# Four products on zeros at the head of TensorE's list in an eight-core attention and feed-forward kernel

## Chip, cores, metric

The kernel runs on all eight cores of one Trainium2 chip: two dies, with cores 0 to 3 on one and 4 to 7 on the other. The cores never speak to each other. The metric is the device time in microseconds of the slowest core, so one late core sets it. Times inside the kernel are counted from that core's own first instruction.

## What is computed

```python
x = L0_attn_x                                        # 4 x 1024 x 128, f32
# stage 1: single-head causal attention, 128 wide, with a residual and a layer norm
x = layernorm(x + softmax(causal(Q K^T / sqrt(128))) V)      # Q, K, V = x W^T + b
# stage 2: six layers, each with shifted tokens
for i in range(6):
    x = attn_layer(shift(x), Wqkv[i], ...) + x       # 16 heads of 64, window 32, l2 norm, rotary
    x = ffn_layer(shift(x), ln, W1[i], W2[i], ...) + x       # layer norm, 2 x 341 wide, gelu gate
x = layernorm(x_stage1 + x)
```

## The kernel before

Each of the four sequences is cut in two halves, and each core computes 640 tokens of one half: five tiles of 128 tokens. Stage 1 holds keys and values for up to 1,024 tokens. In stage 2 the six layers and the five tiles give 30 tile steps, which follow each other as a hand-written list of calls on every engine. The last part is a layer norm over the five tiles and three stores.

Work is ordered by hand. Each engine has its own list, and semaphores tie the lists together: `eng.wait_ge(signal, n)` holds an engine until the count is reached, and everything behind it in that engine's list waits as well.

The head of the program, which the change touches, runs like this:

- **SyncE** issues four first loads (`xin`, the transposed input; `wst`, the stage 1 weights; `bst`, the biases; `ident`), which count on `first_loaded`. Six others count on `loaded`, and then the weights of layer 0 are issued (`raw` pieces, `rot`, `wo`, the feed-forward weights).
- **GpSimd** fills constants and clears `kpad`, `vsb` and `vbd`, and later splits the layer 0 weights in a high and a low part (`split`, line 338), behind ScalarE's rounding (`round_up`, line 331).
- **TensorE** waits for `first_loaded` and makes the projections of stage 1 (line 593): six f32 products, five of 512 columns and one of 128. It then transposes V in eight pieces (line 596), waits for `loaded`, and goes on to scores (lines 559 to 565), transposed probabilities (line 573), values (line 583) and transposed results (line 589). An f32 product of 512 columns is two weight loads and two matmuls in the profile.
- **ScalarE** waits for `first_loaded`, then for each projection, and moves it out of PSUM with the bias (line 895). The function table that it needs is loaded ahead of the first. After these it copies V (line 898), rounds the first weight pieces (line 331) and makes the exponentials (line 884).
- **VectorE** waits for `loaded` before it does anything. Its first work is the row maximum of the scores (line 1153).

The first products of stage 2 are those of line 646 to 648, and the output projection of a tile is line 716. `on` is a buffer of 128 x 1024 f32 in SBUF; stage 1 uses its first 256 columns (`z1`). PSUM bank 7 is first written in stage 1 by the transposes of line 596.

Of the kernel before, what the change touches and what calls it, by code (L numbers as in the profile page):

```python
# [24 lines left out]
P = 128  # L25
# [31 lines left out]
def build(nc, t):  # L57
    ctx = ExitStack()
    with ctx:
        def sb(name, shape, dt=F32):  # L60
            return ctx.enter_context(nc.sbuf_tensor(name, shape, dt))

        def sem(name):
            return ctx.enter_context(nc.semaphore(name))

        ps = ctx.enter_context(nc.psum_tensor("ps", [P, 8, 512], F32))
# [46 lines left out]
        on = sb("on", [P, INNER])  # L113
# [24 lines left out]
        p1 = [t1[:, 0, :], t1[:, 1, :]]  # L138
        pt1 = [prob[:, :].rearrange("p (k c) -> p k c", k=KEYS), pT]
        xin = t2[:, 0, :]  # L140
        z1 = on[:, 0:2 * DIM].rearrange("p (u c) -> p u c", u=2)
        m1 = sb("m1", [P, 2])
        nm1 = sb("nm1", [P, 2])
# [202 lines left out]


        first_loaded, loaded = sem("first_loaded"), sem("loaded")
        pads = sem("pads")
        s1_proj, s1_projsb, s1_vt, s1_v = (sem(n) for n in ("s1_proj", "s1_projsb", "s1_vt", "s1_v"))  # L350
        s1_s, s1_mr, s1_m, s1_exp = (sem(n) for n in ("s1_s", "s1_mr", "s1_m", "s1_exp"))
        s1_pt, s1_ptsb, s1_pv, s1_rl = (sem(n) for n in ("s1_pt", "s1_ptsb", "s1_pv", "s1_rl"))
# [24 lines left out]
        with nc.Block() as block:  # L377
# [169 lines left out]
            def _(pe):  # L547
# [38 lines left out]
                def turn_x(qt):  # L586
                    pe.wait_ge(s1_xn, qt + 1)
                    after(pe, s1_xtsb, qt)
                    nc.tensor.transpose(ps[:, 7, 0:P], xn1[:, qt % 2, :], ident[:, :]).then_inc(s1_xt, 1)

                pe.wait_ge(first_loaded, FIRST_LOADED)
                for r, c, w, bank in PROJ:
                    nc.tensor.matmul(ps[:, bank, 0:w], wst[:, r, :], xin[:, c:c + w], start=True, stop=True).then_inc(s1_proj, 1)
# [553 lines left out]
            def _(dve):  # L1147
                def maxima(qt):
                    u, n = qt % 2, keys_of(qt) * P
                    dve.wait_ge(s1_s, qt + 1)  # L1150
                    if qt >= 2:
                        dve.wait_ge(s1_exp, qt - 1)
                    nc.vector.tensor_reduce(m1[:, u:u + 1], banks(2 * u, 2)[:, 0:n], AX.X, ALU.max).then_inc(s1_mr, 1)
                    dve.wait_ge(s1_mr, qt + 1)
                    nc.vector.tensor_scalar_mul(nm1[:, u:u + 1], m1[:, u:u + 1], -SCALE1).then_inc(s1_m, 1)
# [22 lines left out]
                def norm(qt):  # L1178
# [4 lines left out]
                    nc.vector.tensor_scalar(xn1[:, u, :], z1[:, u, :], ag1[:, u, 0:1], rs1[:, u:u + 1],  # L1183
                                            ALU.subtract, ALU.mult).then_inc(s1_xn, 1)

                dve.wait_ge(loaded, LOADED)
                maxima(0)
                maxima(1)
# [400 lines left out]
```

## Time and profile before

| | us |
|---|---|
| median of three runs | 622.73 |
| lowest and highest of these | 622.13 and 622.94 |
| the profiled execution's own time | 622.78 |
| its span on the slowest core, core 0 | 621.0 |
| spans of the other seven cores | 617.1 to 619.5 |

The span runs from a core's first to its last instruction; the execution's own time holds 1.8 us more around it. On core 0, TensorE's matmuls are busy 568.1 us (91% of the span), VectorE 506.8, GpSimd 467.4 and ScalarE 413.5. The granted clock is the share of TensorE's full 2.4 GHz that the records of the trace show; 0.50 is 1.2 GHz.

### The profile page before, as it was taken

What the parts mean: (1) busy time and instruction counts of PE and PEld (TensorE: products, weight loads), DVE (VectorE), ACT (ScalarE), POOL (GpSimd) and SP (SyncE); (2) the same over time, 40 slices, a digit from 0 to 9 for tenths busy, and PEclk for the clock granted to TensorE, in tenths of its full rate; (3) what the DMA queues carried; (4) which work ended last, traced back from release to release, by engine and by line L of the source; (5) the groups of instructions that cost most, each with busy time, mean ns of one, the idle gap of its engine ahead of it and who ended that gap; (6) DMA issues with size and microseconds to landing.
All of it is one profiled execution on the core that took longest, in us unless ns stands there. A gap on an engine that the chain in (4) does not pass through costs nothing.

```text
span 621.0 us, 17685 instructions; the slowest of 8 cores (617.1 to 621.0 us)
## 1 busy us (share of the span) xinstructions
PE 568.1 (91%) x6675; PEld 468.6 (75%) x6675; DVE 506.8 (82%) x872; ACT 413.5 (67%) x696; POOL 467.4 (75%) x234
## 2 busy tenths in 40 slices
PE   5955899999999999999999999999999989999984
PEld 2654678878788888788787888788887768787873
DVE  0757799899898899898798998798988888998454
ACT  3612576877777768677858678767687847676741
POOL 7446898887788877888876988877898787777411
PEclk9967999999999999999999999999999999999996
DMA  8320434334333354433344343243333213223200
GB/s 230 97 86 13 107 88 104 91 89 132 89 92 91 80 117 104 102 94 93 81 114 119 93 103 78 73 123 109 89 98 82 52 40 74 79 69 82 70 2 21
DMA packets 34590, 55.09 MB, mean 89 GB/s; under 512 B 9806, under 2 KB 14156, under 8 KB 34508
## 3 DMA queue, kind: packets, MB, share of 16 engines
q1 hardware_dynamic: 31258, 50.45, 32.2%
q10 hardware_dynamic: 3250, 3.52, 2.0%
q8 instruction: 55, 0.90, 0.7%
q14 instruction: 27, 0.22, 0.1%
HBM read 22.14 MB, written 0.33 MB: 36 GB/s over the span
## 4 chain that ended last, share of the span: by engine, by line
PE 45%; POOL 24%; DVE 15%; issue 11%; ACT 3%; DMA 1%; SPq 0%; DVEq 0%; POOLq 0%; ACTq 0%
PE ps L625 10%; POOL rn L476 7%; POOL rn L471 7%; PE ps L686 6%; POOL t L489 5%; PE ps L716 4%; PE ps L646 3%; PE ps L761 3%; DVE t L1236 3%; PE ps L707 3%; PE ps L648 3%; PE ps L647 3%; DVE t L1232 2%; DVE ss L1264 2%; PE ps L750 2%
## 5 line engine op out<-in xcount | busy, mean ns | idle before, releaser
L471 POOL TENSOR_TENSOR rn<-ss,half 128x16 f32<-128x16 f32 x30 | 87.3, 2910 | 19.3 <-DVE ss L1273 17.9
L476 POOL TENSOR_TENSOR rn<-ss,half 128x16 f32<-128x16 f32 x30 | 87.1, 2904 | 13.7 <-DVE ss L1277 13.7
L1232 DVE TENSOR_TENSOR t<-ps,rot 128x1024 f32<-128x1024 f32 x60 | 73.1, 1219 | 17.9 <-ACT sq L952 13.6
L480 POOL TENSOR_TENSOR t<-t 128x1024 f32<-128x1024 f32 x30 | 73.0, 2433 | 12.8 <-DVE t L1236 12.7
L484 POOL TENSOR_TENSOR t<-t 128x1024 f32<-128x1024 f32 x30 | 71.1, 2371 | 13.2 <-DVE t L1236 13.0
L1236 DVE TENSOR_TENSOR t<-ps,rot 128x512 f32<-128x512 f32 x120 | 76.6, 680 | 0.0
L625 PE MATMUL ps<-ident,t 128*128 128x128 f32 x480 | 66.1, 278 | 6.9 <-POOL t L489 5.9
L975 ACT COPY kpad<-ps 64x512 f32<-64x512 f32 x120 | 69.7, 580 | 3.8 <-PE ps L625 1.5
L625 PEld LDWEIGHTS ps<-ident,t 128*128 128x128 f32 x480 | 54.6, 142 | 19.0 <-POOL t L489 10.2
L686 PE MATMUL ps<-kpad,qT 128*32 128x128 f32 x1920 | 64.9, 276 | 0.0
L646 PE MATMUL ps<-wqk_lo,xs_hi 128*128 128x512 f32 x120 | 55.2, 460 | 10.0 <-DVE xs_lo L1213 10.0
L686 PEld LDWEIGHTS ps<-kpad,qT 128*32 128x32 f32 x1920 | 48.8, 110 | 16.4 <-issue 16.4
L489 POOL TENSOR_TENSOR t<-t,rn 128x1024 f32<-128x1024 f32 x30 | 57.1, 1904 | 4.5 <-POOL rn L476 0.4
L707 PE MATMUL ps<-vbd,pT 128*32 128x128 f32 x1920 | 58.6, 274 | 1.8 <-DVE ysh L1346 1.7
L707 PEld LDWEIGHTS ps<-vbd,pT 128*32 128x32 f32 x1920 | 50.9, 110 | 12.1 <-issue 10.7
L716 PEld LDWEIGHTS ps<-oT,wo 128*128 128x128 f32 x480 | 57.9, 192 | 1.3 <-issue 0.6
L716 PE MATMUL ps<-oT,wo 128*128 128x128 f32 x480 | 58.6, 276 | 0.2 <-ACT oT L935 0.2
L935 ACT COPY pT<-ps 128x512 f32<-128x512 f32 x60 | 32.6, 589 | 33.3 <-PE ps L625 33.1
L935 ACT COPY oT<-ps 128x512 f32<-128x512 f32 x60 | 32.5, 589 | 32.2 <-PE ps L625 32.2
L1000 ACT ACTIVATE prob<-ps 128x512 f32<-128x512 f32 x60 | 35.7, 598 | 24.0 <-PE ps L697 23.7
L1287 DVE TENSOR_REDUCE nmax<-ps 128x8 fp32r<-128x512 f32 x60 | 41.2, 686 | 10.0 <-PE ps L686 9.2
L648 PE MATMUL ps<-wqk_hi,xs_hi 128*128 128x512 f32 x120 | 49.0, 409 | 0.0
(133 smaller groups left out, 1428.9 us busy)
## 6 DMA issues: line engine op xcount, KB each, us to landing
vbd<-vsb SPq DMA_DIRECT2D x480, 64.0 KB, 2.0
raw<-in_wqkv SPq DMA_DIRECT2D x18, 512.0 KB, 3.8
rot<-in_rot SPq DMA_DIRECT2D x6, 640.0 KB, 5.2
wo<-in_wo ACTq DMA_DIRECT2D x5, 512.0 KB, 3.5
raw<-in_w SPq DMA_DIRECT2D x6, 341.0 KB, 3.2
qk_sc<-in_qk_sc SPq DMA_DIRECT2D x6, 128.0 KB, 5.6
w<-in_w ACTq DMA_DIRECT2D x5, 128.0 KB
t<-in_xT SPq DMA_DIRECT2D x1, 512.0 KB, 3.2
```

The costliest lines, as they stand in the source:

```text
L471: nc.gpsimd.tensor_tensor(rn[:, T % 2, 1, :], ss[:, T % 2, 1, :], half[:, :], ALU.pow).then_inc(k_norm, 1)
L476: nc.gpsimd.tensor_tensor(rn[:, T % 2, 0, :], ss[:, T % 2, 0, :], half[:, :], ALU.pow).then_inc(q_norm, 1)
L480: nc.gpsimd.tensor_tensor(t1[:, 1, :], t1[:, 1, :], t2[:, 1, :], ALU.add).then_inc(k_added, 1)
L484: nc.gpsimd.tensor_tensor(t1[:, 0, :], t1[:, 0, :], t2[:, 0, :], ALU.add).then_inc(q_added, 1)
L489: nc.gpsimd.tensor_tensor(by_head(t1[:, 0, :]), by_head(t1[:, 0, :]), per_head(rn[:, T % 2, 0, :]), ALU.mult).then_inc(q_ready, 1)
L625: mm = nc.tensor.transpose(ps[:, bank, m * P:(m + 1) * P], src[:, o:o + P], ident[:, :])
L646: nc.tensor.matmul(ps[:, bank, :], xs_hi[:, T % 2, :], lo, start=True, stop=False)
L686: mm = nc.tensor.matmul(ps[w * WIN:(w + 1) * WIN, 4 + j, (m % 4) * P:(m % 4 + 1) * P], qT[:, T % 2, m, w * WIN:(w + 1) * WIN], kpad[:, m, ...
L707: mm = nc.tensor.matmul(ps[w * WIN:(w + 1) * WIN, 4 + m // 4, (m % 4) * P:(m % 4 + 1) * P], pT[:, m, w * WIN:(w + 1) * WIN], vbd[:, T % 2, ...
L716: mm = nc.tensor.matmul(ps[:, 1, 0:P], wo[:, m, :], oT[:, m, :], start=(m == 0), stop=(m == PAIRS - 1))
L1232: nc.vector.tensor_tensor(by_head(t1[:, g, :]), src, cos, ALU.mult).then_inc(done, 1)
L1236: nc.vector.tensor_tensor(by_head(t2[:, g, :])[:, :, e:e + DH // 2], src[:, :, DH // 2 - e:DH - e], sin, ALU.mult).then_inc(done, 1)
```

## The change

The columns 512 to 1023 of `on` get the name `warm`. VectorE's list begins with a `memset` of `warm` to zero, ahead of its wait for `loaded`, and signals `warm_ready`. TensorE's list begins with a wait for that signal and four f32 products of 128 x 128 on 128 x 512, all from `warm` into PSUM bank 7, ahead of its wait for `first_loaded`. Nobody reads their result. Line numbers below the added lines grow by 1 to 5: the projections are line 597 in the changed kernel, and the V transposes line 600.

```diff
+        warm = on[:, 512:1024]
         z1 = on[:, 0:2 * DIM].rearrange("p (u c) -> p u c", u=2)
...
-        pads = sem("pads")
+        pads, warm_ready = sem("pads"), sem("warm_ready")
...
+                pe.wait_ge(warm_ready, 1)
+                for i in range(4):
+                    nc.tensor.matmul(ps[:, 7, :], warm[:, 0:P], warm[:, :], start=True, stop=True)
                 pe.wait_ge(first_loaded, FIRST_LOADED)
                 for r, c, w, bank in PROJ:
                     nc.tensor.matmul(ps[:, bank, 0:w], wst[:, r, :], xin[:, c:c + w], start=True, stop=True).then_inc(s1_proj, 1)
...
+                nc.vector.memset(warm, 0.0).then_inc(warm_ready, 1)
                 dve.wait_ge(loaded, LOADED)
                 maxima(0)
```

On TensorE the head of the program stood like this in the kernel before (`t,gl` are the projections' input and weights):

```order
L593 MATMUL ps<-t,gl 128x512 [waits first_loaded]
L593 MATMUL ps<-t,gl 128x128
L593 MATMUL ps<-t,gl 128x512 x4
L596 MATMUL ps<-ident,t 128x128 [waits s1_projsb]
L596 MATMUL ps<-ident,t 128x128 x7
L559 MATMUL ps<-mask,identb 128x512 [waits loaded]
```

The same place on TensorE in the changed kernel:

```order
L594 MATMUL ps<-on 128x512 [waits warm_ready]
L594 MATMUL ps<-on 128x512 x3
L597 MATMUL ps<-t,gl 128x512 [waits first_loaded]
L597 MATMUL ps<-t,gl 128x128
L597 MATMUL ps<-t,gl 128x512 x4
L600 MATMUL ps<-ident,t 128x128 [waits s1_projsb]
L600 MATMUL ps<-ident,t 128x128 x7
L560 MATMUL ps<-mask,identb 128x512 [waits loaded]
```

Four products stand ahead of the wait for the loads; nothing else has moved on any engine but for the one memset on VectorE.

## Rows read from the trace of the kernel before

**Rows 1.** Cores: core, span in us, mean granted TensorE clock.

```profile
core 0: 621.0 us, clock 0.975
...
core 6: 619.5 us, clock 0.979
```

**Rows 2.** Timeline, core 0, 6 to 16 us: start us, us, engine line op [idle before].

```profile
6.40 7.81 PE L593 MATMUL ps<-t,gl 128*128 128x512 f32 x12 [6.40 <-DMA ident<-in_ident]
...
8.56 1.28 ACT L895 ACT_TABLE_LOAD   x1 [8.56 <-PE ps L593]
...
11.25 0.34 PEld L593 LDWEIGHTS ps<-t,gl 128*128 128x128 f32 x1 [0.52 <-issue]
12.11 0.34 PEld L593 LDWEIGHTS ps<-t,gl 128*128 128x128 f32 x1 [0.52 <-issue]
...
12.76 0.19 PEld L593 LDWEIGHTS ps<-t,gl 128*128 128x128 f32 x1 [0.31 <-issue]
...
14.24 0.69 ACT L895 ACTIVATE t<-ps,vec 128x512 f32<-128x512 f32 x1 [0.17 <-PE ps L593]
...
14.98 1.09 PE L596 MATMUL ps<-ident,t 128*128 128x128 f32 x8 [0.78 <-ACT t L895]
```

**Rows 3.** Timeline, core 5, the same place.

```profile
5.75 6.24 PE L593 MATMUL ps<-t,gl 128*128 128x512 f32 x12 [5.75 <-DMA ident<-in_ident]
...
8.83 0.19 PEld L593 LDWEIGHTS ps<-t,gl 128*128 128x128 f32 x1 [0.45 <-issue]
9.21 2.10 ACT L895 ACTIVATE sq<-ps,vec 128x512 f32<-128x512 f32 x4
9.26 0.19 PEld L593 LDWEIGHTS ps<-t,gl 128*128 128x128 f32 x1 [0.24 <-issue]
...
12.78 1.09 PE L596 MATMUL ps<-ident,t 128*128 128x128 f32 x8 [0.78 <-ACT t L895]
```

**Rows 4.** Timeline, core 0, GpSimd's first fills.

```profile
0.74 0.11 POOL L429 MEMSET half<- 128x16 f32 x1 [0.29 <-POOLq L1569]
...
0.89 3.94 POOL L433 MEMSET kpad<- 128x4608 f32 x1
```

**Rows 5.** DMA issues, core 0, issued from 5 to 6.2 us: KB each, median us to landing.

```profile
mean_w<-in_mean_w SPq DMA_DIRECT2D x1, 64.0 KB, 6.6
...
raw<-in_wqkv SPq DMA_DIRECT2D x1, 512.0 KB, 7.8
```

**Rows 6.** Timeline, core 0, ScalarE's first rounding of weights.

```profile
17.22 1.05 ACT L331 CAST wqk_hi<-raw 128x1024 fp32r<-128x1024 f32 x1
```

**Rows 7.** One line's instructions: ns min/median/max, first and last start; cores 0, 6, 7.

```profile
L716 PE MATMUL ps<-oT,wo x480: 271/276/348, 85.3 to 602.3; 128*128 128x128 f32 x160
...
L646 PE MATMUL ps<-wv_lo,xs_hi x60: 389/399/586, 50.1 to 574.7; 128*128 128x512 f32 x60
...
L596 PE MATMUL ps<-ident,t x8: 272/273/330, 13.7 to 14.5; 128*128 128x128 f32 x8
...
L596 PE MATMUL ps<-ident,t x8: 272/272/329, 14.5 to 15.3; 128*128 128x128 f32 x8
...
L716 PE MATMUL ps<-oT,wo x480: 271/275/347, 82.0 to 599.0; 128*128 128x128 f32 x160
...
L646 PE MATMUL ps<-wv_lo,xs_hi x60: 390/399/585, 46.7 to 571.4; 128*128 128x512 f32 x60
```

**Rows 8.** Windows, core 0, then core 7: busy us (instructions) by engine, PEclk, DMA.

```profile
45.00:48.00 3.00, 3.00 (x8) 2.39 (x8) 0.00 (x0) 1.45 (x3) 0.02 (x1) 0.50 0.00 0
...
45.00:48.00 3.00, 3.00 (x14) 2.28 (x13) 1.44 (x2) 2.45 (x4) 0.00 (x0) 1.00 0.00 0
```

**Rows 9.** Timeline, core 0, 32 to 42 us.

```profile
32.57 3.10 DVE L344 TENSOR_TENSOR rot<-rot,qk_sc 128x1280 f32<-128x1280 f32 x1
...
38.28 3.76 PE L583 MATMUL ps<-oT,prob 128*128 128x128 f32 x16 [4.32 <-DVE on L1169]
```

**Rows 10.** Groups by line and shape, VectorE: count | busy us, mean ns | idle before.

```profile
L344 DVE TENSOR_TENSOR rot<-rot,qk_sc 128x1280 f32<-128x1280 f32 x6 | 10.5, 1749 | 0.0
```

## Prediction, made before the changed kernel ran

> **What bounds the kernel now.** The change touches the first 15 us, so I read the cores' spans first, then the timeline of the head, then how the head's end carries through. The cores do the same work, but their spans run from 617.1 to 621.0 us, and core 0, the slowest, sets the time [rows 1]. So the question is what the change does to the late core, and only then to the mean.
>
> In the head, TensorE waits for the first loads until 6.40 us on core 0 and then makes its six projections in 7.81 us [rows 2]. Two things are to be seen there. At first one weight load follows the last after 0.86 us (11.25, 12.11) and takes 0.34 us; from 12.76 on it takes 0.19. On core 5 the short loads are there at 8.83, and follow each other after 0.43 us [rows 3]. These are the two levels of the clock, 1.2 and 2.4 GHz: a half product of 512 columns is 0.86 or 0.43 us. Core 0 went over to the fast level about 6.1 us after its first matmul (12.5 against 6.40), core 5 about 3.0 us after (8.8 against 5.75). I read these as the two ends for all eight. On both TensorE had stood idle before. What costs time in the head is that these projections are TensorE's first work.
>
> The chain of waits goes on from the last projection through ScalarE's move out of PSUM (14.24, 0.69 us) to the V transposes at 14.98 [rows 2], 12.78 on core 5 [rows 3].
>
> **How a shift in the head carries.** After the first loads the chain of waits goes through no transfer whose start has a fixed time. Those nearest to becoming late: `mean_w`, the last of `loaded`, is issued at 5.4 and lands 6.6 later, at 12.0, where TensorE asks for it after the V transposes. The first `raw` piece is issued at 5.9 and lands 7.8 later, at 13.7 [rows 5]; ScalarE takes it at 17.22 [rows 6], so it has 3.5 us of cover, and the gain below is at most 2.6. The second piece lands later, and is wanted later by about as much. The middle of the program is stiffer still: from the first output projection (85.3 on core 0, 82.0 on core 7) to the last V product of stage 2 (574.7 and 571.4) both take 489.4 us [rows 7]. What is won by 82 us is thus still there at 572.
>
> **Part by part.** *The memset on VectorE.* VectorE has nothing ahead of it and would start with the other engines, near 0.74 [rows 4]. No row shows a VectorE memset. GpSimd's `kpad` fill takes 3.94 us for 4,608 columns, 0.85 ns each, so 0.44 us for 512; VectorE's undisturbed scaling of `rot`, 1.48 us for 1,280 columns (worked out below) [rows 9, 10], gives 0.59. I take 0.6 and a handoff of 0.05: TensorE begins at 1.4. It costs nothing else, as VectorE's first real work is far behind.
>
> *The four products.* At the slow level each is two halves of 0.855, so 1.71 us, and four are 6.83. If all ran slow they would end at 8.23, 1.8 us after core 0's loads have landed. But the clock should rise during them: 3.0 to 6.1 us after the first matmul, as the cores show now, is between 4.4 and 7.5 us. What is left at that moment takes half as long. The end is at (1.4 + 6.83 + rise) / 2, that is at 6.3 for the earliest rise and 7.9 for the latest, 7.1 in the middle.
>
> *The projections* begin at 7.1 in place of 6.40, so 0.7 later, but at the fast level from the start. On core 0 the table load begins 2.16 us after the first projection starts (8.56 against 6.40) [rows 2]; two halves faster by 0.43 make this 1.30. The table load and its handoff take 1.30 (8.56 to 9.86). Then ScalarE is the bound, not TensorE: four moves in one row take 2.10 on core 5 [rows 3], two more at 0.60 make 3.30, while TensorE needs ten halves of 0.43, two small ones of 0.11 and a tail, some 4.9 us, which with the last move of 0.69 is 5.6 and less than 1.30 + 1.30 + 3.30 = 5.9. With 0.05 of handoff the V transposes begin 5.95 after the projections' start: at 13.05, against 14.98 on core 0. That is **-1.9 us**, with ends of -1.1 (projections from 7.9) and -2.6 (from 6.4, as soon as the loads land). A core whose clock rose early gains little or nothing: core 5 is at 12.78 now and would be at 12.3 to 13.8. The metric follows the late cores.
>
> *The second effect* is later. TensorE idles 4.32 us up to 38.28 on core 0 [rows 9], behind VectorE's scaling of `rot`, and the other cores have the same pause. The granted clock falls there, and how it comes back differs: from 45 to 48 us core 0 has 0.50 and gets 8 matmuls done, core 7 has 1.00 and gets 14 [rows 8]. From the V transposes to the first output projection core 0 takes 70.3 us (14.98 to 85.3), core 7 only 67.5 (14.5 to 82.0) [rows 2, 7]. The middle of the two is 68.9. Core 0 is slowest because it had both a late rise and a long stretch here, 1.4 over the middle. The change doesn't touch this stretch, but it redraws it, since the pause meets the clock at another moment. I see no reason for a sign in that. 46.3 us then remain on core 0 after 574.7 [rows 1, 7].
>
> **The sum.** If core 0 keeps its other stretches, its span is 621.0 - 1.9 = 619.1. If it falls back to the middle stretch, it is 617.7, and another core sets the time. Core 6, now 619.5 [rows 1], reaches the transposes at 13.7 [rows 7]; at 13.05 it gains 0.7, to 618.8. So the slowest span is 618.8 or 619.1; I take 619.0. With the 1.8 us around it the time is **620.8 us**, -2.0 against 622.78 of the profiled execution, which lies 0.05 over the median, and so -0.3%.
>
> A page has a rule that could speak against the memset. What rows show: the scaling of `rot` takes 3.10 us while GpSimd splits weights [rows 9], and (10.5 - 3.1) / 5 = 1.48 us in its five other places [rows 10]; so VectorE and GpSimd can hold each other up by whole instructions. The Trainium skill (SBUF — State Buffer, on the shared port pair) says that this needs a VectorE instruction with two SBUF inputs or in a two-port mode. By that rule a memset isn't held, the first rival is void and the sum stays at 620.8; without the rule its price is what stands below.
>
> **Rivals.**
>
> *Slower, the memset is held behind `kpad`.* If GpSimd's fill from 0.89 to 4.83 [rows 4] keeps the memset out, it ends near 5.5, and that is when the four products start. With a rise 3.0 to 6.1 later they end at (5.5 + 6.83 + 10.0) / 2 = 11.2, and the V transposes come at 17.1: 2.1 us later than core 0 now, 624.9. It decides as soon as the memset ends later than about 3 us. For it: the 3.10 us above. Against it: that instruction reads two SBUF operands, a memset none. Chance 0.05.
>
> *Slower, the zeros don't raise the clock.* If products on zeros leave the clock low, all four take 6.83 and end at 8.23 on every core. The projections start 1.8 later, and their rise comes as now after them or at best by 12.5. The transposes come 1 to 1.8 us later: 623.8 to 624.6. No row has a product on zeros alone. Chance 0.09.
>
> *No change.* The gain in the head is there on the mean, but the slowest core loses it between 34 and 82 us, where the stretches differ by up to 2.8 us (70.3 against 67.5), or at the end. The late core of the new draw would have a good head and a bad stretch, for example 13.9 + 70.3 + 489.4 + 46.3 = 619.9, and 621.7 as the time. 0.24.
>
> *More than forecast.* Head and stretch both fall well for all eight: about 618.0 and 619.8. Part of the faster case, 0.15.
>
> **How the numbers follow.** The forecast has 0.47 and its better variant 0.15, together 0.62. The no-change rival has 0.24, mostly at 621.6 to 622.7, and the two slower ones 0.14. A measurement of this kernel tells about 0.2% (1.25 us) from no change. Faster by more is 0.62, within it 0.24, slower 0.14. The range for 8 in 10 goes from 619.6 (the best draw) to 623.4 (the redrawn stretch at its worst, and the mild end of the zeros rival).
>
> **What would show it.** The memset on VectorE ends near 1.4. Line 594 runs from 1.4 to 6.3-7.9, with the short weight loads in its second half. Line 597 starts at 6.4 to 7.9 on every core with all its loads at 0.19. The V transposes (line 600) begin at 12.3 to 13.9 on all eight, where they were spread from 12.8 to 15.0. The stretch from the first output projection to the last V product is 489.4 again. If line 597 still shows loads of 0.34 us, the rise isn't where I put it; if the transposes are early and the span is not, the stretch from 34 to 82 us took it back.

## The result and the profile after

| | before | changed |
|---|---|---|
| median of 12 runs, us | 623.10 | 620.77 |
| lowest and highest, us | 621.98 to 623.67 | 620.18 to 622.89 |
| ratio of the runs, 95% interval | | 0.9975 (0.9967 to 0.9983) |
| spans of the profiled execution, us | 617.1 to 621.0 | 615.6 to 618.8 |
| mean of all eight spans over the executions, us | 619.1 to 619.5 (61 executions) | 617.7 (12) |

The change makes the kernel 0.25% faster. The forecast was 620.8. The line for the mean of the spans is worked out from the spans of every execution; it is less noisy than the slowest core, and I use it beside the ratio below. In some executions of most kernels, the one before included, two to eight cores ran at a mean granted clock of 0.80 to 0.96 and the time was 633 to 701 us; ratios and means of the spans leave these out.

The cores' spans of the changed kernel, beside [rows 1]:

```profile
core 0: 615.6 us, clock 0.985
...
core 4: 618.8 us, clock 0.981
core 5: 618.8 us, clock 0.978
```

The timeline of the head on core 0 (start us, us, engine line op, in brackets what ended the idle time before), which answers to [rows 2]:

```profile
0.89 3.94 POOL L434 MEMSET kpad<- 128x4608 f32 x1
0.92 0.48 DVE L1190 MEMSET on<- 128x512 f32 x1 [0.92 <-PEq L1574]
...
1.46 6.08 PE L594 MATMUL ps<-on 128*128 128x512 f32 x8 [1.46 <-DVE on L1190]
...
5.88 0.34 PEld L594 LDWEIGHTS ps<-on 128*128 128x128 f32 x1 [0.52 <-issue]
...
6.51 0.19 PEld L594 LDWEIGHTS ps<-on 128*128 128x128 f32 x1 [0.29 <-issue]
...
7.37 4.68 PE L597 MATMUL ps<-t,gl 128*128 128x512 f32 x12
...
8.48 1.28 ACT L899 ACT_TABLE_LOAD   x1 [8.48 <-PE ps L597]
...
9.77 2.10 ACT L899 ACTIVATE sq<-ps,vec 128x512 f32<-128x512 f32 x4
...
13.08 1.10 PE L600 MATMUL ps<-ident,t 128*128 128x128 f32 x8 [1.03 <-ACT t L899]
```

The memset runs beside GpSimd's fill and isn't held by it. The weight loads of line 594 (PEld) change from 0.34 us, at 5.88, to 0.19, at 6.51, so the clock goes up to 2.4 GHz during the zeros. The twelve matmuls of the projections then take 4.68 us, where they took 7.81 [rows 2]. They start 0.97 us later and the V transposes come 1.9 us earlier, at 13.08 against 14.98.

On core 5, whose clock had risen early before [rows 3], the same place reads:

```profile
4.80 0.19 PEld L594 LDWEIGHTS ps<-on 128*128 128x128 f32 x1 [0.29 <-issue]
...
6.54 4.78 PE L597 MATMUL ps<-t,gl 128*128 128x512 f32 x12
...
12.37 1.10 PE L600 MATMUL ps<-ident,t 128*128 128x128 f32 x8 [1.04 <-ACT t L899]
```

Here the gain is 0.4 us (12.37 against 12.78). Over the eight cores the V transposes begin at 12.4 to 13.4 us, and the spread of 2.2 us that the head had before is 1.1 us.

### The profile page after: what moved, and what is told of

It is laid out like the page before. It is cut to its first block, busy times and chain, and to the rows that moved or that the text cites. A ratio compares the mean times of both kernels' runs of the same rounds, so it can differ in the third digit from the quotient of the medians.

```text
span 618.8 us, 17702 instructions; the slowest of 8 cores (615.6 to 618.8 us)
## 1 busy us (share of the span) xinstructions
PE 569.8 (92%) x6683; PEld 469.1 (76%) x6683; DVE 506.9 (82%) x873; ACT 413.4 (67%) x696; POOL 467.3 (76%) x234
## 4 chain that ended last, share of the span: by engine, by line
PE 50%; POOL 19%; DVE 16%; issue 10%; ACT 4%; SPq 0%; DMA 0%; ACTq 0%; DVEq 0%; POOLq 0%
PE ps L629 10%; PE ps L690 6%; POOL rn L477 6%; POOL rn L472 5%; PE ps L720 5%; PE ps L711 4%; POOL t L490 4%; PE ps L650 3%; DVE t L1241 3%; PE ps L765 3%; PE ps L652 3%; PE ps L651 3%; DVE t L1237 2%; PE ps L754 2%; DVE ss L1269 2%
## 5 line engine op out<-in xcount | busy, mean ns | idle before, releaser
L481 POOL TENSOR_TENSOR t<-t 128x1024 f32<-128x1024 f32 x30 | 72.9, 2430 | 12.4 <-DVE t L1241 12.2
```

Of the source, the lines that this page charges most:

```text
L481: nc.gpsimd.tensor_tensor(t1[:, 1, :], t1[:, 1, :], t2[:, 1, :], ALU.add).then_inc(k_added, 1)
```

## Experiments

The theory: TensorE's clock is at its low level when the loads land, work ahead of them raises it in time, and what the head gains or loses reaches the end. Rival theories: what was saved is some cost of TensorE's first instructions; something later absorbs a shift of the head; the gain is only a new draw of the stretch from 34 to 82 us, where the clock falls once more. In each diff below, lines with - are the changed kernel's.

### One tiny product in place of four

```diff
-                for i in range(4):
-                    nc.tensor.matmul(ps[:, 7, :], warm[:, 0:P], warm[:, :], start=True, stop=True)
+                nc.tensor.matmul(ps[:, 7, 0:8], warm[:, 0:P], warm[:, 0:8], start=True, stop=True)
```

> The four products are cut to one of 128 x 128 on 128 x 8, so TensorE has its first instruction at 1.45 us but does nearly no work. Clock theory (work ahead of the loads is what raises the clock): line 595 starts as the loads land (5.8 to 6.8 us), with weight loads of 0.34 us at first, and the clock rises 3.0 to 6.1 us after them; the V transposes spread from 12.8 to 15.0 us over the cores and the ratio to the kernel before is 1.000 (0.999 to 1.001). First-use theory (what the four products took away is some cost of TensorE's first instructions): the projections are fast at once and the ratio is 0.9975 or lower, as with all four.

Measured: ratio to the kernel before 1.000 (0.9985 to 1.0014), mean of the spans 618.8 against 619.1 before on the same chip. The timeline of core 2:

```profile
1.45 0.59 PE L593 MATMUL ps<-on 128*128 128x8 f32 x2 [1.45 <-DVE on L1189]
6.65 7.19 PE L596 MATMUL ps<-t,gl 128*128 128x512 f32 x12 [4.60 <-DMA ident<-in_ident]
```

TensorE has had its first instruction, and the projections still take 7.19 us (6.24 to 7.81 on the two cores shown before). The first-use theory falls. The memset and its wait cost nothing that can be measured.

### The head held back, with no products

```diff
-                pe.wait_ge(warm_ready, 1)
-                for i in range(4):
-                    nc.tensor.matmul(ps[:, 7, :], warm[:, 0:P], warm[:, :], start=True, stop=True)
+                pe.wait_ge(warm_ready, 5)
...
-                nc.vector.memset(warm, 0.0).then_inc(warm_ready, 1)
+                for held in (t1[:, :, :].rearrange("p a c -> p (a c)"), qT[:, :, :, :].rearrange("p a m c -> p (a m c)"),
+                             on[:, :], prob[:, :], pT[:, :, :].rearrange("p m c -> p (m c)")):
+                    nc.vector.memset(held, 0.0).then_inc(warm_ready, 1)
```

> No products are added; TensorE's first wait is for five fills on VectorE of 7,168 columns in all, which should end near 7.7 us, so that the projections start 0.9 to 1.9 us later than the loads land. It leaves the clock as it was and moves the head alone. Carried theory (a shift of the head reaches the end one to one): the mean of the eight spans grows by about 1.3 us, and the slowest by 0.8 to 1.8 us, ratio 1.001 to 1.003. Rival, absorbed (something between 15 and 82 us is fixed in time, and the gain of the change came from elsewhere): ratio 1.000 and the first output projection where it was.

Measured: ratio 1.003 (1.0016 to 1.0044), mean of the spans 620.7 against 619.1. The fills ended later than planned. Core 0:

```profile
8.42 6.54 PE L595 MATMUL ps<-t,gl 128*128 128x512 f32 x12 [8.42 <-DVE pT L1190]
...
11.57 0.34 PEld L595 LDWEIGHTS ps<-t,gl 128*128 128x128 f32 x1 [0.52 <-issue]
12.22 0.19 PEld L595 LDWEIGHTS ps<-t,gl 128*128 128x128 f32 x1 [0.32 <-issue]
```

All eight cores start at 8.42, which is 2.0 us later than the mean of 6.4 before; the V transposes come 2.0 us later on the mean of the eight (16.15 against 14.14), and the spans 1.6 us. So a shift of the head reaches the end for the larger part, and the rival by which it is absorbed falls. Where the missing 0.4 us went isn't shown; in the profiles the stretch from the V transposes to the first output projection takes 68.2 us on the mean here, 68.5 with the tiny product and 69.0 before, so it differs by more than that from kernel to kernel.

The rows settle one rival more, that the clock rises by itself some time after the start of the program. With nothing ahead of the projections the weight loads on core 0 still take 0.34 us at 11.57 and are short from 12.22 on, where in the changed kernel they are short from 6.51.

### Eight products in place of four

```diff
-                for i in range(4):
+                for i in range(8):
```

> Eight products on zeros in place of four. Clock theory: the rise is at 4.4 to 7.5 us as with four, so four more fast products cost 4 x 0.855 = 3.4 us and the projections start at 9.8 to 11.4 us; the V transposes come at 15.5 to 17.1, 3.4 us later than with four, and the time is 3.4 us over that of four: 624.2, ratio 1.003. If the number of products didn't matter because TensorE has slack in the head, the ratio would stay at 0.9975.

Measured: ratio 1.004 (1.0028 to 1.0052) where 1.003 was expected, mean of the spans 621.3, which is 3.5 us over the 617.7 with four. Core 0:

```profile
1.46 8.54 PE L594 MATMUL ps<-on 128*128 128x512 f32 x16 [1.46 <-DVE on L1190]
...
9.84 4.68 PE L597 MATMUL ps<-t,gl 128*128 128x512 f32 x12
```

The 3.4 us that four more fast products cost come out whole. Together with the tiny product this brackets the change: hardly any work gives nothing, four products give 1.4 to 1.8 us on the mean, eight lose 2.1. Products that run after the clock is up and after the loads have landed are pure delay.

### Three products in place of four

```diff
-                for i in range(4):
+                for i in range(3):
```

> Three products on zeros in place of four: they end at 5.5 to 6.6 us, about when the loads land (5.8 to 7.0), so the projections aren't held back any more by up to 1 us. The clock rises at 4.4 to 7.5 as before, in the late cases during the projections. V transposes at 11.9 to 13.2 us. Theory: 0 to 0.8 us better than four in the head, most of it on cores that were early anyway; time 620.3, ratio 0.996 to 0.998. If the short idle time between the zeros and the loads lets the clock stay low, the projections are slow on such cores and the ratio is 1.000.

Measured: ratio 0.9975 (0.9963 to 0.9988), mean of the spans 618.0. In its profile the V transposes begin 0.3 us earlier on the mean of the eight cores than with four (12.62 against 12.92), as forecast, but this isn't to be seen in the time: the median was 621.4 where 620.3 was expected, with the kernel before at 623.5 in the same rounds. On seven cores the projections are fast from their first weight load, although TensorE is idle for up to 1.3 us between the zeros and the loads' landing; on core 0 the first load still takes 0.33 us. Three and four are the same here.

### The changed kernel once more, beside the others

> The changed kernel as it is, on the same chip and in the same rounds as the three kernels below. Wanted because the granted clock of four cores of the kernel with the filled pause was 0.81 from 12.6 to 172.8 us, ahead of where that kernel differs from the changed one. If the head alone brings this level on (projections at 2.4 GHz on all cores at once), it shows here too, and the time is 633 to 636 us in part of the executions. If it needs the filled pause, this kernel shows none of it: 620.8 us, ratio 0.9975.

Measured: ratio 0.9973 (0.9959 to 0.9987), mean of the spans 617.7. It repeats the result on another occasion, and none of its 13 executions lay between 633 and 636 us. Its profile also gave the case on which one experiment below rests.

### Four products in TensorE's next pause

```diff
                     turn_x(1)
+                    for i in range(4):
+                        nc.tensor.matmul(ps[:, 0, :], warm[:, 0:P], warm[:, :], start=True, stop=True)
                     first_values(TILES - 1)
```

It keeps the four products at the head. It was run twice: in the first try two or four cores took 631 to 634 us in each of the eight executions, and the result was 633.7 to 636.0 us in place of 619.3. The numbers below are the second's.

> The changed kernel with four more products on zeros, into PSUM bank 0, in TensorE's pause of 4.3 us behind the scaling of rot (ahead of the last first_values). Theory (after the head, the largest difference between cores is where the clock falls in this pause and when it is back): four fast products take 3.4 us and end before the pause does, the granted clock stays 1.00 through 36 to 50 us on every core, the 18 products of stage 2's first tile take 4.2 us in place of up to 6.8, and the first output projection comes at 80.0 to 81.0 us on all cores, against 80.5 to 82.6 now. Time 619.3, ratio 0.994 to 0.996. Rival (the products aren't on the path there, VectorE and GpSimd set the pace): the first output projection stays where it was and the ratio is 0.9975.

> The kernel with the pause filled once more. If the level of 0.81 belongs to this kernel, all its executions show it again on two to four cores, 633 to 636 us. If it was the chip's at that moment, it is gone: the undisturbed cores of the first try took 613.8 to 618.6 us, so the slowest of eight would be 617.5 and the time 619.3, ratio 0.994 to 0.996.

Measured in the second: ratio 0.9938 (0.9921 to 0.9955), median 619.25, mean of the spans 616.1 against 619.5 before. The timeline of core 2 shows the pause, with the new products in it, and behind it what is left of it; the last row is the first output projection's line (ns min/median/max, first and last start):

```profile
31.29 3.60 PE L612 MATMUL ps<-on 128*128 128x512 f32 x8
...
35.77 2.02 PE L584 MATMUL ps<-oT,prob 128*128 128x128 f32 x16 [0.88 <-DVE on L1175]
...
L722 PE MATMUL ps<-oT,wo x480: 270/275/348, 78.8 to 597.4; 128*128 128x128 f32 x160
```

The sixteen matmuls behind the pause took 3.76 us at the low clock on core 0 before [rows 9], and take 2.02 now. Windows, core 2: length, busy us (instructions) of TensorE's matmuls, its weight loads, VectorE, ScalarE and GpSimd, then the granted clock, share and GB/s of the DMA:

```profile
36.00:41.00 5.00, 3.13 (x22) 2.60 (x22) 2.00 (x8) 0.91 (x4) 1.66 (x4) 1.00 0.59 171
41.00:46.00 5.00, 3.70 (x16) 2.65 (x15) 2.98 (x4) 4.57 (x7) 0.48 (x1) 1.00 0.00 0
46.00:51.00 5.00, 0.00 (x0) 0.00 (x0) 4.97 (x6) 0.00 (x0) 4.89 (x3) 0.82 0.00 0
```

The clock holds through the pause and falls only in the next one. The first output projection came at 78.8 us here, and at 80.0 on the mean of the eight, against 81.8 and 81.3 in the two profiles of the changed kernel. The expectation of 80.0 to 81.0 on all cores was too narrow (78.8 to 81.4), since on two cores the clock still fell between 41 and 42 us (81.2 and 81.4); the time was right.

### The pause alone, without the head

```diff
                 pe.wait_ge(warm_ready, 1)
-                for i in range(4):
-                    nc.tensor.matmul(ps[:, 7, :], warm[:, 0:P], warm[:, :], start=True, stop=True)
```

(From the kernel with the filled pause.)

> The four products at the head are taken out again, the memset and the wait for it stay, and the four products in the pause behind the scaling of rot stay. Theory (head and pause are separate gains, since the head is worth 1.3 to 1.6 us by the clock at 6 us and the pause 1.9 us by the clock at 36 us): projections slow again, V transposes spread from 12.8 to 15.0, the clock at 1.00 through the pause, time 619.3 + 1.6 = 620.9, ratio 0.996 to 0.998. Rival (what the head's products gave is mainly the draw of the later clock): 619.3 to 619.8 as with both.

Measured: ratio 0.997 (0.996 to 0.9981), median 621.0 where 620.9 was expected, mean of the spans 617.4 against 619.3 before. So the pause alone gives 1.9 us on the mean, the head alone 1.4 to 1.8, and both together 3.4. They add up within this noise. If the head's products worked mainly by a new draw of the later clock, they would be worth little once that stretch is taken care of.

### Both pauses

```diff
-                values(0, 1); project_k(1); project_q(1, 0); turn_k(0, 0); turn_k(0, 1)
+                values(0, 1)
+                for i in range(5):
+                    nc.tensor.matmul(ps[:, 5, :], warm[:, 0:P], warm[:, :], start=True, stop=True)
+                project_k(1); project_q(1, 0); turn_k(0, 0); turn_k(0, 1)
```

(The four products of the first pause and those at the head are kept.)

> The pause filled as before, and five more products on zeros into PSUM bank 5 in the next pause of TensorE (6.7 us ahead of project_k of tile 1). Theory: five fast products take 4.3 us, the clock doesn't fall there, the twelve products behind them take 2.8 us in place of 4.0 to 5.1 and the first output projection comes 1 to 2 us earlier than with one pause filled: slowest span 616, time 618, ratio 0.992 to 0.994. Where the clock is low as they start they take up to 8.5 us and hold the products behind by 1.9; then nothing is won over one pause.

Measured: ratio 0.9935 (0.9917 to 0.9953), median 619.48, mean of the spans 616.0. That is the same as with one pause filled. The products of tile 1 stayed slow, as the clock fell behind the five products, at 52 to 55 us, just when the twelve began, and the first output projection came at 79.8 us on the mean, against 80.0 with one pause. This expectation was wrong.

### One wait more on GpSimd

```diff
-                scale_q(23); add_k(24); split_weights(5, W1_PIECE); add_q(24); norm_k(24)
+                scale_q(23)
+                pool.wait_ge(xn_split, 13)
+                add_k(24); split_weights(5, W1_PIECE); add_q(24); norm_k(24)
```

(The changed kernel with this edit alone; its pauses aren't filled.) The head and the stretch to 82 us don't explain all of the spread. From the first output projection to the last V product core 4 of the changed kernel takes 491.0 us, the others 489.5 to 489.8. Core 4's rows:

```profile
L720 PE MATMUL ps<-oT,wo x480: 270/275/348, 81.7 to 600.3; 128*128 128x128 f32 x160
...
L650 PE MATMUL ps<-wv_lo,xs_hi x60: 390/404/587, 46.3 to 572.7; 128*128 128x512 f32 x60
```

The place is near 470 us. In the timelines of the repeated run, core 6, which is late, and core 0, which isn't:

```profile
471.40 2.35 POOL L481 TENSOR_TENSOR t<-t 128x1024 f32<-128x1024 f32 x1
471.47 2.56 DVE L1356 TENSOR_TENSOR xn_lo<-xn,xn_hi 128x256 fp32r<-128x256 f32 x1 [0.19 <-ACT xn L1014]
...
470.35 0.43 DVE L1356 TENSOR_TENSOR xn_lo<-xn,xn_hi 128x256 fp32r<-128x256 f32 x1
470.43 2.56 POOL L481 TENSOR_TENSOR t<-t 128x1024 f32<-128x1024 f32 x1
```

Whichever of the two starts first makes the other wait, and in these rows it is decided by less than 0.1 us. If GpSimd is first, VectorE's subtraction takes 2.56 us in place of 0.43, and TensorE's up products wait for it; if VectorE is first, GpSimd's addition takes 2.56 us in place of 2.35. The Trainium skill (SBUF — State Buffer, Who interferes with whom) says that a VectorE instruction with two SBUF inputs contends with a GpSimd instruction that reads SBUF. The trace agrees, with the 2.56 us. The four products don't bring this about: with the tiny product it is there on three cores of eight (2.44 to 2.62 us).

> The changed kernel with one wait more on GpSimd: add_k(24) waits for VectorE's low_part(12) (xn_split at 13). On one core of eight in the changed kernel's profile, and on three of eight in its repeat, this instruction of VectorE took 2.6 us in place of 0.41 to 0.58, because GpSimd's add_k(24) had begun 0.03 to 0.07 us ahead of it, and such a core was 1.3 us later from there on, or 3.8 us where the clock fell as well. Theory (this is what is left of the cores' spread and sits on the slowest core in about half of the executions): the 2.6 us are gone on all cores, no core takes over 236.5 us from product 100 to the last of line 650, the mean of the cores falls by 0.3 to 0.6 and the slowest by 0.5 to 1.2: time 620.0, ratio 0.995 to 0.997. Rival (the hold-up moves to the next pair of instructions): ratio stays at 0.9973.

Measured: ratio 0.9965 (0.9951 to 0.9978), mean of the spans 617.6, mean of the slowest span 618.8 against 619.4 and 619.5 in the two runs of the changed kernel. In the profile the instruction takes 0.41 to 0.55 us on all eight cores, and no core takes over 236.5 us for the later half. The hold-up is gone; its worth, about 0.6 us on the slowest core, lies within the intervals, and it isn't shown by the times. The mean of the spans, expected to fall by 0.3 to 0.6, stayed where it was (617.6 against 617.7), and the median was 620.8 where 620.0 was expected.

### The pause filled, and the wait

Four products at the head, four in the first pause, and GpSimd's wait of the last section.

> The first pause filled with four products, and the wait of GpSimd's add_k(24). If the two add up: 619.3 - 0.8 = 618.5, ratio 0.992 to 0.9935.

Measured: ratio 0.9933 (0.9918 to 0.9947), median 618.90, mean of the spans 615.6. With the same pause filled but no such wait it was 0.9938 and 616.1. Expected was 618.5.

### Seven products in the second pause, and the wait

```diff
-                for i in range(5):
+                for i in range(7):
```

(From the kernel with both pauses filled, with the wait of the last two.)

> Both pauses filled, the second with seven products (6.0 us of its 6.7) in place of five, and the wait of add_k(24). With five the clock still fell at 52 to 55 us, behind their end, on all eight cores, and the twelve products after it were slow as before. Theory: with seven it stays at 1.00 on most cores, the products of tile 1 take 2.8 us in place of 4.0 to 5.1, the first output projection comes 1.0 to 1.5 us earlier than with one pause filled, time 617.3, ratio 0.990 to 0.992. Where the clock is low as they start they take up to 12 us and hold the tile back by 5 us: then the slowest core is worse, 621 or more.

Measured: ratio 0.9933 (0.992 to 0.9947), median 618.54, mean of the spans 615.7. The granted clock does what was wanted; core 4:

```profile
40.00:48.00 8.00, 8.00 (x28) 5.09 (x28) 4.29 (x6) 4.73 (x8) 1.80 (x2) 1.00 0.07 29
48.00:56.00 8.00, 5.43 (x21) 3.08 (x20) 7.32 (x10) 1.04 (x2) 7.89 (x4) 1.00 0.07 16
56.00:64.00 8.00, 5.55 (x84) 3.90 (x83) 6.83 (x9) 4.57 (x8) 6.37 (x4) 1.00 0.39 91
```

On four of the eight cores the clock stayed at 2.4 GHz from 5 to 605 us. Yet the time is that of the kernel above it, and the 617.3 expected was missed. In the profiles the first output projection is 1.0 us earlier on the mean of the cores (79.4 against 80.4), and so is the last V product of stage 2 (569.2 against 570.2). Behind it 0.6 us is lost: the end takes 46.3 us in place of 45.7. It is longest on cores 1, 2 and 7 (47.0 to 47.3), and these three are the only ones with a granted clock of 0.50 in all of 604 to 608 us. One profile of each can't show that this is the rule. It is the lowest median of all, 0.7% under the kernel before, but it can't be told from the one with one pause filled and the wait.

## Why the prediction was right

*The memset* was forecast from 0.74 to 1.34 and ran from 0.92 to 1.40; TensorE began at 1.46 where I had 1.4. The rival in which `kpad` holds it back is out by the rows above: both fills ran side by side, as the rule named in the prediction has it.

*The four products* did what the sum says. Forecast was a rise 3.0 to 6.1 us after the first of them; on the eight cores it came 3.1 to 5.5 us after. The projections were forecast at 6.4 to 7.9 and started at 6.5 to 7.7, on the mean at 7.15 where I had 7.1. The rival in which zeros don't raise the clock falls with this.

*The projections and ScalarE.* Here one term was mis-sized a little. The table load began 1.11 us after the first projection (7.37 to 8.48), not 1.30, and so the V transposes come 5.7 to 5.8 us behind the projections' start and not 5.95. I had taken off only the two half products; the whole of the 2.16 us went down to about half. On core 0 the V transposes came at 13.08, forecast 13.05, because its projections began 0.3 later than my middle and took 0.24 less: on this core two small errors cancelled.

*How the shift carries.* The held-back head and the eight products confirm it: 1.6 of 2.0 us and 3.5 of 3.4 us reached the end. In the change itself the V transposes come 1.2 us earlier on the mean (12.9 against 14.1), and the spans are shorter by 1.4 to 1.8. The statement that the middle is stiff failed on one core of eight: 491.0 us and not 489.4, and in the repeated run on more (489.6 to 492.3), by the 2.6 us instruction near 470 us, which I had not seen since in the profile of the kernel before it took 0.43 to 0.56 us on all eight cores.

*The second effect.* I left the stretch from the V transposes to the first output projection without a sign, and on the mean of the eight it is unchanged (68.9 us against 69.0). But no core of the two profiles of the changed kernel takes over 69.3 us for it, where core 0 took 70.3 [rows 2, 7]. The products at the head can't be credited with that: with the tiny product and with the head held back, where the clock rises as late as before, no core takes over 69.2 us either.

*The sum* hit, but not by the core that I named, and this is the step that missed. I had core 0 at 619.1 or 617.7, or core 6 at 618.8, set the time, with core 0's end of 46.3 us. Core 0 took 615.6, by a short stretch (67.4) and a short end (45.6), and core 6 618.0. The slowest were cores 4 and 5, both at 618.8: core 4 by the 491.0, core 5 by its end. Core 5 needs 47.6 us after its last V product, core 0 only 45.6:

```profile
L650 PE MATMUL ps<-wv_lo,xs_hi x60: 390/398/587, 44.9 to 570.0; 128*128 128x512 f32 x60
...
L650 PE MATMUL ps<-wv_lo,xs_hi x60: 390/404/587, 46.1 to 571.2; 128*128 128x512 f32 x60
```

The windows of the end, core 0 and then core 5, fit this:

```profile
604.00:608.00 4.00, 3.06 (x25) 2.95 (x26) 1.05 (x3) 1.10 (x3) 0.00 (x0) 0.88 0.00 0
608.00:612.00 4.00, 1.05 (x4) 0.38 (x2) 3.62 (x20) 0.00 (x0) 1.40 (x3) 0.50 0.00 0
...
604.00:608.00 4.00, 2.95 (x16) 2.95 (x17) 0.74 (x3) 1.28 (x4) 0.00 (x0) 0.66 0.00 0
608.00:612.00 4.00, 2.57 (x12) 2.02 (x12) 1.58 (x7) 0.49 (x2) 0.00 (x0) 0.50 0.00 0
```

In the last part TensorE works little, and the granted clock falls. Cores 5 and 1 have the lowest from 604 to 608 us (0.66 and 0.68, the others 0.80 to 1.00) and the longest ends (47.6 and 47.2). On core 5 twelve matmuls are left after 608 us, on core 0, which is 1.2 us ahead at its last V product, four. That the clock makes the ends differ is argued from this and not tested. Against my sum for core 0 (13.05 + 70.3 + 489.4 + 46.3) core 5 has -0.7 in the head, -1.2 in the stretch before 82 us, +0.3 in the middle and +1.3 at the end, which nearly cancel. The mechanism and the head's sum were right; that the total fell within 0.1 us of the median is luck.

*No change* and *more than forecast*, the two other cases, are both seen among the single executions: from 620.18, nearly the 619.8 of the better case, to 622.89. The spans of the cores differ from one execution to the next, and the median over many is what the change moves.

## What to carry to other kernels

If TensorE's first work follows an idle wait for loads, look at how long its weight loads take: 0.34 us against 0.19 shows that the clock is at 1.2 GHz, even where the granted clock of the profile reads 1.00. Products on a memset tile can raise it in the shadow of the loads, and they should end about when the loads land: here one of 8 columns did nothing, three and four gave the same, and each one beyond costs its full length (0.855 us). A later pause can be worth as much, but each has to be tried: filling the first gave 1.9 us on the mean, filling the second nothing that was measured. If the cores of a chip do the same work at different times, the granted clock in such pauses is the first place to look.

## What was not expected

- The granted clock reads 1.00 for 0 to 12 us on core 0 of the kernel before, though the weight loads are slow there [rows 2]. The trace has no record of the clock before its first change, and what the windows show ahead of that isn't measured.
- A single instruction of VectorE near 470 us takes 2.56 or 0.43 us, as it starts 0.07 us behind or 0.08 ahead of one of GpSimd, and this moves the core's end by 1.3 us. Where TensorE's clock falls as well in the longer wait (granted 0.57 from 474 to 478 us on core 6 of the repeated run), the later half of that core's work took 238.6 us, where the cores without the hold-up took 236.0 to 236.2, and it ended last, at 620.7.
- Keeping the clock up without a break from 5 to 605 us on half of the cores gave nothing more over the executions than filling one pause.
- In the first try of the filled pause four cores had a granted clock of 0.81 for most of the time between 12.8 and 172.8 us, a level between the two. It started ahead of the added products, and the profile of the second try doesn't have it. The filled pause isn't needed for it: the kernel with GpSimd's wait and no filled pause had one execution of 633.6 us with two cores at a mean granted clock of 0.936, where the late cores of the first try have 0.937 to 0.939. Its cause stays open.
